# Experts' tokens transposed with two signals, the first weights' low halves made inside the threshold search, and the last wait on SyncE

### What does this kernel compute?

```python
E, K, CF = 8, 2, 1.25                      # D = 256, F = 1024
logits = xf @ router_w.T                   # N tokens
probs = softmax(logits); topw, topi = top_k(probs, K)
topw = topw / (topw.sum(-1) + 1e-06)
# each expert keeps its `capacity` heaviest tokens
keep = rank < int(CF * N / E)
disp[e, pos] = xf[token]                   # gather
g = einsum('ecd,edf->ecf', disp, wg); u = einsum('ecd,edf->ecf', disp, wu)
eo = einsum('ecf,efd->ecd', silu(g) * u, wd)
out[token] += eo[e, pos] * weight          # scatter-add
```

### What was edited?

Four edits. The transposed tokens of tiles 0 to 2 go to banks 4 and 5 (one bank for each half of D), those of tiles 3 and 4 to bank 6, with a signal after tile 2 and one after tile 4; the halves are made as 128x384, 128x384 and 128x512. TensorE waits for the first two pieces ahead of the first pair of products and for the third ahead of the second pair. The low halves of expert 0's first weights are made as 16 pieces of 128x256, one behind each count's comparisons, and no longer behind the routing. The wait for the last addition to the output stands on SyncE, not on GpSimd.

```diff
+        QUARTER = PIECE // 4
+        QUARTERS = 2 * DK * 4
...
+                def first_lo(n):
+                    (_, hi, lo), at = first_tiles[n // 4], slice(n % 4 * QUARTER, (n % 4 + 1) * QUARTER)
+                    dve.wait_ge(raw_hi, len(pieces) + n // 4 + 1)
+                    dve.tensor_tensor(lo[:, at], raw[n // 4][:, at], as_f32(hi[:, at]), ALU.subtract).then_inc(first_cut, 1)
+
                 def count(js):
                     for j in js:
                         last = dve.tensor_scalar(at_least[j], wm_turned, trial[:, j:j + 1], 0.0, ALU.is_ge, ALU.add,
                                                  accum_out=counted_here[:, j:j + 1])
                     last.then_inc(part_q_ready, 1)
+                    first_lo(counts[0])
                     counts[0] += 1
...
+                for n in range(COUNTS, QUARTERS):
+                    first_lo(n)
...
-        TURN = ((4, 0, 512), (5, 512, 512), (6, 1024, DK * CAP - 1024))
+        FRONT_T = (ET + 1) // 2
+        BACK = (ET - FRONT_T) * P
+
+        def turned_piece(i, part):
+            if i < DK:
+                return part[:, i * CAP:i * CAP + FRONT_T * P], bank[4 + i][:, 0:FRONT_T * P]
+            return (part.rearrange("p (k n) -> p k n", k=DK)[:, :, FRONT_T * P:CAP],
+                    bank[6][:, 0:DK * BACK].rearrange("p (k n) -> p k n", k=DK))
...
+                sp.wait_ge(eo_added, 16 * ET * E)
...
-                pool.wait_ge(turned_e, 1)
+                pool.wait_ge(turned_e, 2)
...
-                pool.wait_ge(eo_added, 16 * ET * E)
...
                 def hi_xT():
-                    act.wait_ge(turned_e, tu.next())
-                    for b, o, n in TURN:
-                        act.activation(xT_p[0][:, o:o + n], bank[b][:, 0:n], ACT.Copy).then_inc(xT_hi, 1)
+                    for i in range(DK + 1):
+                        if i in (0, DK):
+                            act.wait_ge(turned_e, tu.next())
+                        hi, src = turned_piece(i, xT_p[0])
+                        act.activation(hi, src, ACT.Copy).then_inc(xT_hi, 1)
...
                         for k in range(DK):
-                            c = k * ET + t
-                            last = pe.transpose(bank[4 + c // 4][:, (c % 4) * P:(c % 4 + 1) * P], x_e[:, t, k * P:(k + 1) * P],
-                                                ident[:, :])
-                    last.then_inc(turned_e, 1)
+                            b, c = (4 + k, t) if t < FRONT_T else (6, k * BACK // P + t - FRONT_T)
+                            last = pe.transpose(bank[b][:, c * P:(c + 1) * P], x_e[:, t, k * P:(k + 1) * P], ident[:, :])
+                        if t in (FRONT_T - 1, ET - 1):
+                            last.then_inc(turned_e, 1)
...
-                        pe.wait_ge(first_cut, len(first))
-                    pe.wait_ge(xT_cut, xc.next(3))
+                        pe.wait_ge(first_cut, QUARTERS)
...
+                        if u < 2:
+                            pe.wait_ge(xT_cut, xc.next(1 if u else DK))
...
                 def lo_xT():
-                    for b, o, n in TURN:
+                    for i in range(DK + 1):
                         dve.wait_ge(xT_hi, xh.next())
...
-                dve.wait_ge(raw_hi, len(pieces) + len(first))
-                for j, (_, hi, lo) in enumerate(first):
-                    dve.tensor_tensor(lo, raw[j], as_f32(hi), ALU.subtract).then_inc(first_cut, 1)
                 lo_xT()
```

More of the change, by code:

```diff
@@ L781, in build @@
         PIECE = 1024
+        QUARTER = PIECE // 4
+        QUARTERS = 2 * DK * 4
         first = [(w[0, k * P:(k + 1) * P, :], *(part[:, (n * DK + k) * PIECE:(n * DK + k + 1) * PIECE] for part in gu_p))
                  for n, w in enumerate((wg, wu)) for k in range(DK)]
+        first_tiles = first
         (prob, eqm, cand, oh1, oh2, wm, memb, ge, keep, first_t, by_e, run, turned, iota_e, slot_e, tmp, tmp2, iota100,
@@ L2165, in build @@
         DOWN = (7, 0, 1, 2, 3)
-        TURN = ((4, 0, 512), (5, 512, 512), (6, 1024, DK * CAP - 1024))
-        assert ET == len(DOWN) and DK * CAP > 1024
+        FRONT_T = (ET + 1) // 2
[5 more added lines that the diff above has]
+                    bank[6][:, 0:DK * BACK].rearrange("p (k n) -> p k n", k=DK))
+        assert ET == len(DOWN) and FRONT_T * P >= EH and DK * BACK <= 512
         UPS = 2 * NFE
@@ L2228, in cut_next @@
                                            ALU.subtract).then_inc(gu_cut, 1)
-                    pool.wait_ge(turned_e, e + 2)
+                    pool.wait_ge(turned_e, 2 * (e + 2))
                     take_weights(e + 1)
@@ L2352, in lo_xT @@
                 def lo_xT():
-                    for b, o, n in TURN:
+                    for i in range(DK + 1):
                         dve.wait_ge(xT_hi, xh.next())
-                        dve.tensor_tensor(xT_p[1][:, o:o + n], bank[b][:, 0:n], as_f32(xT_p[0][:, o:o + n]),
-                                          ALU.subtract).then_inc(xT_cut, 1)
+                        hi, src = turned_piece(i, xT_p[0])
+                        dve.tensor_tensor(turned_piece(i, xT_p[1])[0], src, as_f32(hi), ALU.subtract).then_inc(xT_cut, 1)
                 def expert(e, more):
```

### What did one profiled run look like?

The page is one execution under the profiler, slowest core; times in us unless marked ns, Lnnn a source line. Parts: engine busy times, 40 slices in busy tenths (PEclk is TensorE's granted clock), DMA queues, the critical chain, the costliest instruction groups (busy, mean ns, idle before and its releaser), DMA issues. The chain is left out here.

```text
span 2511.8 us, 50780 instructions
## 1 busy us (share of the span) xinstructions
PE 2361.5 (94%) x19574; PEld 2108.5 (84%) x19574; DVE 1789.8 (71%) x4784; ACT 1505.7 (60%) x4487; POOL 502.5 (20%) x459
## 2 busy tenths in 40 slices
PE   8889999999999999999999999999999932999997
PEld 6778898889888988888898889888988831999997
DVE  5788787777777777777787777777777667454552
ACT  3567766676667666766766676667667510444442
POOL 4330120012001201120120012001200101556553
PEclk9889999999999999999999999999999965999999
DMA  7633354225322532343244225322532411234331
GB/s 228 230 101 102 110 156 132 85 92 174 113 85 94 173 114 85 119 135 118 85 157 133 84 92 172 115 85 93 172 98 88 140 59 53 85 96 119 93 79 22
DMA packets 127228, 286.50 MB, mean 114 GB/s; under 512 B 15158, under 2 KB 69642, under 8 KB 126986
## 3 DMA queue, kind: packets, MB, share of 16 engines
q1 hardware_dynamic: 119308, 272.60, 34.3%
q0 software_dynamic: 7680, 10.65, 2.4%
HBM read 256.83 MB, written 26.38 MB: 113 GB/s over the span
## 5 line engine op out<-in xcount | busy, mean ns | idle before, releaser
L1129 ACT ACTIVATE arena<-bank,nmx 128x256 f32<-128x256 f32 x1024 | 481.6, 486 | 36.5 <-DVE nmx L1594 33.3
L1135 ACT ACTIVATE arena<-bank 128x512 f32<-128x512 f32 x464 | 255.0, 596 | 273.0 <-PE bank L1374 271.2
L1344 PE MATMUL bank<-parts 128*128 128x256 f32 x3072 | 410.8, 284 | 2.7 <-DVE parts L1589 2.5
L1344 PEld LDWEIGHTS bank<-parts 128*128 128x128 f32 x3072 | 386.3, 192 | 4.4 <-DVE parts L1589 2.9
L1594 DVE TENSOR_REDUCE nmx<-bank 128x2 f32<-128x512 f32 x512 | 330.8, 682 | 27.6 <-PE bank L1365 25.9
L1603 DVE TENSOR_SCALAR arena<-arena,rrec 128x256 f32<-128x256 f32 x1024 | 324.3, 359 | 18.0
L1382 PE MATMUL bank<-arena 128*64 128x256 f32 x2048 | 277.5, 392 | 9.2 <-ACT arena L1140 5.4
L1374 PE MATMUL bank<-ident,arena 128*128 128x128 f32 x2048 | 279.4, 279 | 0.6 <-DVE arena L1603 0.6
L977 POOL TENSOR_SCALAR veps<-aggr 128x2 f32<-128x2 f32 (+1 forms) x56 | 13.4, 240 | 1323.4 <-DVE aggr L1560 1101.1
L1365 PEld LDWEIGHTS bank<-parts 64*128 64x128 f32 x3072 | 197.1, 185 | 91.9 <-issue 84.6
L1599 DVE RECIPROCAL rrec<-rsum 128x2 f32<-128x2 f32 x512 | 84.8, 166 | 248.3 <-ACT arena L1129 247.5
(11 more groups left out here) (299 smaller groups left out, 3630.4 us busy)
## 6 DMA issues: line engine op xcount, KB each, us to landing
parts<-cut_tiles SPq DMA_DIRECT2D x372, 512.0 KB, 3.5
cut_tiles<-parts SPq DMA_DIRECT2D x24, 512.0 KB, 3.0
attn<-in_L_ffn_wd_dram SPq DMA_DIRECT2D x8, 1024.0 KB, 5.6
attn<-in_L_ffn_wg_dram SPq DMA_DIRECT2D x7, 1024.0 KB, 5.0
attn<-in_L_ffn_wu_dram SPq DMA_DIRECT2D x7, 1024.0 KB, 8.6
xg<-in_x_dram SPq DMA_DIRECT2D x12, 512.0 KB, 5.5
ctx_nat<-in_ctx_dram SPq DMA_DIRECT2D x12, 512.0 KB, 4.6
out_dram<-z SPq DMA_DIRECT2D x8, 512.0 KB, 5.1
```

The costliest lines, as they stand in the source:

```text
L1129: last = act.activation(probs[N % 2][u][:, t, :], bank[u][:, t * S:(t + 1) * S], ACT.Exp, bias=nmx[:, u, t:t + 1], accum_out=rsum[:, u, t: ...
L1135: act.activation(pT[u][:, :, :], bank[2 + u][:, :].rearrange("p (k q) -> p k q", k=BT), ACT.Copy).then_inc(pT_saved, 1)
L1344: last = pe.matmul(b[:, w * S:(w + 1) * S], tile[i][:, w, k, :], src[j][:, k, cols], start=(k == 0 and n == 0), stop=(k == DK - 1 and n == 2))
```

### How fast was the old version?

| what | value |
|---|---|
| time, median of 3 runs | 2513.84 us (2513.75 to 2514.03) |
| the profiled execution's own time | 2513.51 us |
| its span | 2511.8 us |
| mean granted TensorE clock | 0.967 |
| PE busy | 2361.5 us (94%) |
| DVE busy | 1789.8 us (71%) |
| ACT busy | 1505.7 us (60%) |
| POOL busy | 502.5 us (20%) |
| granted clock in slices 33 and 34 of 40 (2009 to 2135 us) | 6 and 5 tenths |
| PE busy in slices 33 and 34 | 3 and 2 tenths |
| idle time of PE before L2323 (1536 matmuls) | 7.1 us, 4.7 of them ended by DVE L2381 |

### Faster or slower?

Run time stayed within half a per cent, down by 0.16%.

The changed kernel takes 2509.73 us (median of 18 runs, 2507.54 to 2511.24) against 2513.8 us before (18 runs beside it): ratio 0.9984, 95% interval 0.9978 to 0.9990, so 4.0 us faster, between 2.5 and 5.5. The forecast was 2510.5.

What follows compares the result with a forecast made beforehand. TensorE is busy for 94% of the span, but the change acts in the routing, where VectorE's chain sets the time, and before the first expert. Terms -2.3 - 1.0 + 0.3 - 0.3 = -3.3 us gave 2510.5 us, between 2508.3 and 2512.2.

Steps and rivals of the forecast that it cites:

- The first products start 2.3 us sooner after the transposes: Between the last transposes and expert 0's first products: of TensorE's 2.43 us wait, some 2.3 us go.
- The gathers land 1.0 us sooner: Gather issues behind the routing: 1.38 us less with VectorE idle, taken as 1.0 because transfers may give back a part.
- The search costs 0.3 us more: In the search's counts: each quarter piece takes 0.3 to 0.4 us, just fits, and adds 0.02 us per count.
- The end is 0.3 us shorter: After the last addition's issue: waiting on another engine may shorten the close by 0.3 us.
- for the saved results, which stays: At the seven turns between experts: they lie under other products, and the wait for saved results stays; no term in the sum.
- The strongest way to the other side: Search and gathers: sixteen subtractions add 0.25 us or more per count, 4 us in all, gathers no earlier; about 2515 us.
- The case for a gain above 0.2%: Whole kernel: 5 us needed, from the gathers' full 1.4 us and over 1 us at the end; chance 0.17.

### Why was the prediction right, and where its terms missed?

The main cause of the 4.0 us is that TensorE no longer waits between transposing expert 0's tokens and its first products: 2.44 us of waiting are gone (3.12 to 0.68 us from the last transposes' start to the first product), and TensorE's clock rises sooner for it, which shortens expert 0's products by 1.1 to 1.45 us more. With the transposes in two parts, each with its own signal, as the only change, the kernel took 2510.43 us against 2513.44; with the old wait put back into the changed kernel for expert 0, 1.5 us of waiting returned and expert 0's products went from 29.55 to 30.58 us.

- *The first products start 2.3 us sooner after the transposes.* Right: 2.44. The halves of tiles 0 to 2 are made while the last gathers are under way, and the third piece is ready before the first pair of products ends.
- *The gathers land 1.0 us sooner.* The mechanism was right, the size off: the last transposes come 0.66 us sooner after the first gather's issue (11.18 us, mean of four kernels in which VectorE no longer subtracts beside the gathers, against 11.84, mean of three in which it does). The first issue fell from 1.60 to 1.26 us only, where I had taken the third issue's 0.95, the second from 1.68 to 0.96. In the profiled runs the last transfer was issued 1.1 us sooner after the first issue and landed 0.6 sooner. The forecast gave back a part because the transfers share the queues with three weight loads; by the profile the gathers and the loads are on different queues (q0 and q1), but they share the DMA engines, whose busy share stands at 1.0 through the gathers in both kernels. Whether the loads cost the 0.4 us was not tried. The Trainium skill, page "SBUF — State Buffer", section "Who interferes with whom", says that a VectorE instruction with two SBUF inputs contends with a GpSimd instruction that reads SBUF. The subtractions have two such inputs and the gathers take their token numbers from SBUF; the trace agrees, with 1.60 and 1.68 us beside the subtractions and 1.26 and 0.96 without. Later gathers, issued beside subtractions of 128x320 that take one input from PSUM, took 0.95 us. No run moved one input alone, so that the issues are longer for this reason is argued, not shown.
- *The search costs 0.3 us more.* Wrong in sign. A piece of the low halves takes 0.42 us, of which 0.33 pass before the next instruction starts, and VectorE had idled 0.42 us in each count of three trials; the counts still follow each other after 2.65 us. The search even became 0.33 us shorter: 42.06 or 42.07 us in the five kernels without the pieces, 41.72 to 41.74 in the four with them. The shorter ones lack one stall of 0.24 us between a VectorE instruction and the reading of its accumulator, about 24 us into the search, behind which the next count follows after 2.96 us. What made that stall was not tried.
- *The end is 0.3 us shorter.* Too small: 0.97 us. From the last addition's issue to the end it is 8.30 us with the wait on GpSimd (mean of five kernels), 7.33 with it on SyncE (mean of four).
- *Between experts the wait is "for the saved results, which stays".* This step failed. The wait for saved results does still end last at each of the seven passages from expert to expert, but the wait for the transposed tokens, long fulfilled, was moved behind it, and TensorE works through it after the release: 0.25 us where it was 0.14, 0.77 us in all. With that wait put ahead again, 0.14 us was back at all seven, and the kernel took 2508.23 us, which by time alone is not clear of the changed kernel's 2509.73.
- *The clock was left out.* Expert 0's 192 products took 30.46 to 30.94 us in the five kernels where TensorE sat idle for 0.7 to 2.4 us ahead of them, and 29.20 to 29.55 in the three where the last transposes run straight into them. With the old wait kept and filled with eleven transposes of a constant they took 28.55; with eight, which left 0.72 us idle, 30.58 (one run each). The Trainium skill, page "TensorE: Matmul & The Clock Gate", Part 1, says that the gate goes by how busy TensorE has been recently; by that rule a wait filled to its end should raise the clock as well as a wait removed, and the trace agrees, with the 28.55 us. The 30.58 us with 1.9 of 2.6 us filled show no such gain.

The sum of the terms was -3.3 us. Added up stage by stage from the two profiled executions, without the part ahead of the search, which the change does not touch, the difference is -4.3. The two missing terms (-1.1 for the clock, +0.8 for the passages) mostly cancel each other, the end was forecast 0.7 us too small and the search 0.6 too pessimistic, and the gathers 0.4 too hopeful. That the total came out within 0.8 us is in part luck. The strongest way to the other side, 0.25 us more in each count, did not occur. The case for a gain above 0.2% was loosely added: -2.3, -1.4 and +0.3 leave 1.6 us to be found at the end, and not just over 1. The parts' times alone (2510.43 us for the two-part transposes, 2512.22 for the low halves in the search, 2512.45 for the last wait on SyncE; ratios 0.9990, 0.9995 and 0.9992, each with an interval of about 0.0009 to either side) are too wide to rank the parts; the ranking rests on the stages of the traces, which repeat within 0.02 us in the search and 0.5 us elsewhere, while the part ahead of the search differs by 4.5 us among the profiled runs.

### What carries over to other kernels?

Where a phase's first products need only part of what is being transposed or converted, give that part its own signal. Look at the granted clock of the products behind a wait: removing the wait gave back 1.1 to 1.45 us here beside the 2.44 us of the wait itself, and in one run filling it right to its end gave back 2.1 us (28.55 for 30.65). When one wait is split or moved, keep the one that ends last at the end of the engine's chain of waits: a fulfilled wait behind it cost 0.11 us at every passage. Work that fitted into an engine's idle time was free here; read the room for it from the row that waits (0.42 us for pieces of 0.42 us, with 0.09 us left). What more work than that costs was not tried.

### What did the runs show of the hardware that was not expected?

- With 0.72 us of idle time ahead of the first product TensorE stayed at 1.2 GHz for 4.9 us after it (first product at 2138.13, clock up at about 2143.0), though it had been busy for 1.9 us just before the idle time; with 0.09 us idle and 2.35 us of work before it the clock rose 0.3 us after the first product. These are one trace each.
- GpSimd's issue of an indirect DMA took 1.68 us beside VectorE's 128x1024 subtractions from SBUF and 0.96 us without them.
- The close of the program is 0.97 us shorter when SyncE holds the last wait instead of GpSimd, the engine that issued the DMA. What GpSimd does in that time the profile does not show.
